# A transformer layer in one kernel: how row maxima are split, where four products stand, and when statistics are taken

**Profile.** One profiled execution on the slowest core, in us unless ns is written; L12 is line 12 of the kernel. 1 busy time (PEld: TensorE's weight loads), 2 busy tenths in 40 slices (PEclk: granted clock), 3 DMA queues, 4 the chain that ended last, 5 costly groups with the idle time before them and its releaser, 6 DMA issues.

```text
span 610.8 us, 10067 instructions
## 1 busy us (share of the span) xinstructions
PE 550.3 (90%) x3586; PEld 234.5 (38%) x3586; DVE 409.0 (67%) x782; ACT 310.6 (51%) x629; POOL 240.6 (39%) x200
## 2 busy tenths in 40 slices
PE   0698987997989999999999999999998999998867
PEld 0443534533433343343343343343343333343432
DVE  5889686768877677677677677677567712522562
ACT  0832535212246667567566667667556565652330
POOL 4004656524565655655655655655401100100100
PEclk9799899798999999999999999999999999999997
DMA  9912123241612243413213217242400030101011
GB/s 311 381 72 78 53 83 116 79 165 40 170 60 80 78 123 114 146 53 117 75 53 115 76 54 251 78 122 79 147 1 2 2 137 31 41 18 47 7 69 69
DMA packets 43601, 57.95 MB, mean 95 GB/s; under 512 B 3526, under 2 KB 34374, under 8 KB 42528
## 3 DMA queue, kind: packets, MB, share of 16 engines
q1 hardware_dynamic: 42972, 57.21, 28.5%
q10 hardware_dynamic: 580, 0.11, 0.1%
HBM read 32.01 MB, written 25.17 MB: 94 GB/s over the span
## 4 chain that ended last, share of the span: by engine, by line
PE 65%; DVE 21%; issue 4%; ACT 4%; POOL 3%; DMA 2%; SPq 0%; ACTq 0%; POOLq 0%; DVEq 0%
PE bank L1077 10%; PE bank L977 9%; PE bank L939 9%; PE bank L957 8%; PE bank L1087 8%; PE bank L889 8%; PE bank L899 6%; DVE rmax L830 4%; PE bank L1017 3%; DVE stats L672 3%; DVE mparts L843 2%; PE bank L879 2%; DVE big L687 2%; DVE wl L738 2%; DVE rmax L840 2%
## 5 line engine op out<-in xcount | busy, mean ns | idle before, releaser
L830 DVE TENSOR_REDUCE rmax<-bank 128x1 f32<-128x512 f32 (+3 forms) x384 | 199.3, 552 | 96.3 <-PE bank L957 93.3
L620 ACT ACTIVATE big<-bank 128x512 f32<-128x512 f32 (+3 forms) x384 | 181.6, 492 | 131.9 <-PE bank L939 127.8
L957 PE MATMUL bank<-kst,qst 104*128 104x512 f16 (+3 forms) x384 | 125.4, 330 | 10.2 <-DVE rmax L830 9.8
L939 PE MATMUL bank<-qst,kst 106*128 106x512 f16 (+3 forms) x384 | 125.7, 329 | 3.1 <-ACT big L620 2.8
L515 POOL TENSOR_TENSOR rot<-t,sin_s 64x512 f32<-64x512 f32 x64 | 83.0, 1296 | 80.6 <-ACT t L613 77.7
L1077 PE MATMUL bank<-big,ones 128*32 128x512 f32 (+3 forms) x768 | 81.8, 498 | 0.0
L1087 PE MATMUL bank<-big,rows 128*32 128x512 f32 (+3 forms) x768 | 79.5, 486 | 0.0
L939 PEld LDWEIGHTS bank<-qst,kst 106*128 106x128 f16 x384 | 36.8, 96 | 90.6 <-issue 39.3
L524 POOL TENSOR_TENSOR rhl<-t,rhl 128x512 f16<-128x512 f32 x32 | 37.6, 1175 | 62.2 <-ACT rhl L634 62.2
L957 PEld LDWEIGHTS bank<-kst,qst 104*128 104x128 f16 x384 | 37.8, 98 | 46.7 <-DVE rmax L830 16.1
L534 POOL TENSOR_TENSOR cl<-cf,ch 128x512 f16<-128x512 f32 x16 | 18.8, 1175 | 93.0 <-ACT ch L652 93.0
(11 more groups left out here) (106 smaller groups left out, 698.9 us busy)
## 6 DMA issues: line engine op xcount, KB each, us to landing
spread<-rhl SPq DMA_DIRECT2D x32, 256.0 KB, 2.2
qst<-spread SPq DMA_DIRECT2D x16, 384.0 KB, 3.7
kst<-spread SPq DMA_DIRECT2D x16, 384.0 KB, 3.9
x<-rows SPq DMA_DIRECT2D x4, 1024.0 KB, 4.3
spread<-rhl SPq DMA_DIRECT2D x32, 128.0 KB, 2.1
rows<-in_L_attn_x_dram SPq DMA_DIRECT2D x3, 1024.0 KB, 14.2
xh<-ch SPq DMA_DIRECT2D x4, 512.0 KB, 5.6
xl<-cl SPq DMA_DIRECT2D x4, 512.0 KB, 6.7
```

Source lines behind the costliest of these rows:

```text
L620: nc.scalar.activation(probs[:, st % P_PLACES, h, 0:n], pb[u % 2][:, 0:n], ACT.Exp, scale=EXP_SCALE).then_inc(s_eb, 1)
L830: nc.vector.tensor_reduce(rmax[:, at:at + 1], a_bank(u)[:, 0:n], AX.X, ALU.max, negate=True).then_inc(s_max, 1)
L939: nc.tensor.matmul(pb[u % 2][:, 0:n], kst[0:ROWS_B, g % SETS, h, j * P:(j + 1) * P], qst[0:ROWS_B, g % SETS, h, q0:q0 + n], start=True, st ...
L957: nc.tensor.matmul(a_bank(u)[:, 0:n], qst[0:ROWS_A, g % SETS, h, i * P:(i + 1) * P], kst[0:ROWS_A, g % SETS, h, half * HALF:half * HALF + ...
```

**Timings so far.**

| | us |
|---|---|
| time, median of 3 runs (lowest, highest) | 615.34 (614.55, 616.1) |
| profiled execution, its own time | 612.61 |
| its span in the trace | 610.8 |
| PE busy | 550.3 (90%) |
| DVE busy | 409.0 (67%) |
| ACT busy | 310.6 (51%) |
| POOL busy | 240.6 (39%) |

**Computes.**

```python
x = x + 0.5 * ffn(layernorm(x))
x = x + attn(layernorm(x), w_q, w_k, w_v, w_o)      # 16 heads of 32, rope, block mask (all causal blocks of 64)
x = x + 0.5 * ffn(layernorm(x))
# ffn(x) = layernorm(x, gamma, beta) @ ternary(weight).T + bias
```

**Change tried.** Three things are changed.

1. The 8 maxima of a head are transposed as fp32. ACT then makes the high fp16 part from the bank, and DVE the low part from the bank and the high part; two transfers of one row each replace one of two rows. DVE's two operations on `mparts` go. ACT's copy stands ahead of the step's exponential instead of behind it.
2. Products 4 to 7 of batch 0's last feed-forward step leave the loop. Products 4 and 5 stand between the loop and the output products of batch 1; products 6 and 7 stand behind batch 1's product 3, which moves behind the second set of transposes. Batch 1's last columns go to `ch`, `cl` instead of `xh`, `xl`, and some banks change.
3. Each tile's `bn_stats` stands directly behind the update of that tile; only the aggregation stays where the four had been.

```diff
@@ DVE, after a head's last maximum
-                    link(nc.vector.tensor_tensor(rmax[:, at + 4:at + 8], rmax[:, at + 4:at + 8],
-                                                 rmax[:, at + 8:at + 12], ALU.min))
-                    link(nc.vector.tensor_scalar(mparts[:, s, 0, :], rmax[:, at:at + 8], 1.0 / MAX_SCALE, None, ALU.mult))
-                    nc.vector.scalar_tensor_tensor(mparts[:, s, 1, :], rmax[:, at:at + 8], 1.0 / MAX_SCALE,
-                                                   mparts[:, s, 0, :], ALU.mult, ALU.subtract).then_inc(s_mp, 1)
+                    nc.vector.tensor_tensor(rmax[:, at + 4:at + 8], rmax[:, at + 4:at + 8],
+                                            rmax[:, at + 8:at + 12], ALU.min).then_inc(s_mp, 1)
@@ PE, five steps later
-                    nc.tensor.transpose(max_bank(n)[0:2 * TILES, 0:P // 2].bitcast(F16),
-                                        mparts[:, n % 2, :, :].rearrange("p a t -> p (a t)"),
-                                        ident16[:, :]).then_inc(s_mtr, 1)
+                    nc.tensor.transpose(max_bank(n)[0:TILES, 0:P], rmax[:, A_UNITS * (n % HEADS):A_UNITS * (n % HEADS) + TILES],
+                                        ident[:, :]).then_inc(s_mtr, 1)
@@ ACT, a step later (now ahead of that step's Exp)
-                    nc.scalar.activation(mrows[:, n % 2, :], max_bank(n)[0:2 * TILES, 0:P // 2].bitcast(F16), ACT.Copy).then_inc(s_mrows, 1)
+                    nc.scalar.activation(mrows[:, n % 2, 0, :], max_bank(n)[0:TILES, 0:P], ACT.Copy, scale=1.0 / MAX_SCALE
+                                         ).then_inc(s_mhigh, 1)
@@ DVE, in the same step (ahead of that step's maximum)
+                if e := max_head(k, MAX_PLACE + 1):
+                    n = GH * e[0] + e[1]
+                    dve.wait_ge(s_mhigh, n + 1)
+                    nc.vector.scalar_tensor_tensor(mrows[:, n % 2, 1, :], max_bank(n)[0:TILES, 0:P], 1.0 / MAX_SCALE,
+                                                   mrows[:, n % 2, 0, :], ALU.mult, ALU.subtract).then_inc(s_mrows, 1)
@@ SP
-                    sp.dma_start(qst[MAX_ROW:ROWS_B, g % SETS, h, :], mrows[:, n % 2, :]).then_inc(s_mdma[h], 16)
+                    for a in range(2):
+                        sp.dma_start(qst[MAX_ROW + a:MAX_ROW + a + 1, g % SETS, h, :], mrows[:, n % 2, a, :]).then_inc(s_mdma[h], 16)
@@ DVE, statistics
+            def tile_statistics(bl, r, src):
+                nc.vector.bn_stats(stats[:, 4 * bl + r, :], src[:, r, :]).then_inc(s_link, 1)
+                links[0] += 1
@@ DVE, start
-            ffn_update(0, ...), ffn_update(1, ...), weight_low(0, 0..1), ffn_update(2, ...), weight_low(0, 2..3)
-            ffn_update(3, ...)
-            statistics(0, 0, 3, *ONCE, blocks[0][0])
+            for r in range(4):
+                ffn_update(r, f1_bank[0], blocks[0], s_ffn1[0], s_up1[0])
+                dve.wait_ge(s_up1[0], r + 1)
+                tile_statistics(0, r, blocks[0][0])
+                if r < 3:
+                    weight_low(0, r)
+            gather(0, 0, 3, *ONCE)
+            weight_low(0, 3)
@@ DVE, loop
                         ffn_update(n, f1_bank[1], blocks[1], s_ffn1[1], s_up1[1])
+                        dve.wait_ge(s_up1[1], n + 1)
+                        tile_statistics(n // 4, n % 4, blocks[1][n // 4])
...
-                    if k == F3_STEP[n] + 3:
+                    if n < 4 and k == F3_STEP[n] + 3:
                         ffn_update(n, f3_bank[0], resid[0], s_ffn3[0], s_up3[0])
...
                     attention_update(o[0], o[1])
+                    dve.wait_ge(s_oup[o[0]], o[1] + 1)
+                    tile_statistics(o[1] // 4, o[1] % 4, resid[o[0]][o[1] // 4])
@@ DVE, tail: updates 4 to 7 of batch 0 stand between batch 1's stages
-            statistics(1, 1, 12, *TWICE, resid[1][1])
+            tile_statistics(1, 3, resid[1][1])
+            gather(1, 1, 12, *TWICE)
+            ffn_update(0, f3_bank[1], resid[1], s_ffn3[1], s_up3[1])
             normalize(1, 1, 12, resid[1][1], y3[1][1], s_y3[1])
-            for r in range(4):
-                ffn_update(r, f3_bank[1], resid[1], s_ffn3[1], s_up3[1])
-            for n in range(4, 8):
-                f_low(n, f3[1], xh, xl, s_f3[1], s_fl3[1])
+            ffn_update(1, f3_bank[1], ...); ffn_update(2, f3_bank[1], ...)
+            f_low(4, ...); ffn_update(3, f3_bank[1], ...); f_low(5, ...)
+            ffn_update(6, f3_bank[0], ...); f_low(6, ...); f_low(7, ...); ffn_update(7, f3_bank[0], ...)
@@ PE, tail
+            def late_product(r):
+                if r >= 6:
+                    pe.wait_ge(s_up3[0], r - 1)
+                product(f3_bank[0][r], r, xh, xl, range(9), s_ffn3[0])
+
+            pe.wait_ge(s_fl3[0], 8)
+            late_product(4)
+            late_product(5)
             for r in range(4, TILES):
                 pe.wait_ge(s_oup[1], r - 1)
-                output_products(1, r, range(3 * GROUPS))
+                pe.wait_ge(s_ch, 2 * ALL)
+                output_products(1, r, range(GROUPS))
+                pe.wait_ge(s_cl, 2 * ALL)
+                output_products(1, r, range(GROUPS, 3 * GROUPS))
...
-            for r in range(4):
-                if r == 3:
-                    pe.wait_ge(s_up3[1], 1)
-                product(f3_bank[1][r], r, xh, xl, range(9), s_ffn3[1])
+            for r in range(3):
+                product(f3_bank[1][r], r, ch, cl, range(9), s_ffn3[1])
             pe.wait_ge(s_y3[1], 8)
             for cc in range(CC):
...
                 transposed(y3_bank[1][4 + cc], y3[1][1], cc, s_ytr3[1])
+            pe.wait_ge(s_up3[1], 1)
+            product(f3_bank[1][3], 3, ch, cl, range(9), s_ffn3[1])
+            late_product(6)
+            late_product(7)
             pe.wait_ge(s_fl3[1], 8)
             for r in range(4, TILES):
...
-                product(f3_bank[1][r], r, xh, xl, range(9), s_ffn3[1])
+                product(f3_bank[1][r], r, ch, cl, range(9), s_ffn3[1])
```

More of the change, by code:

```diff
@@ L102, in macaron @@
         ident = sb("ident", [P, P], F32)
-        ident16 = sb("ident16", [P, P], F16)
         ones = sb("ones", [P, P], F32)
@@ L115, in macaron @@
         rmax = sb("rmax", [P, HEADS * A_UNITS], F32)
-        mparts = sb("mparts", [P, 2, 2, TILES], F16)
-        mrows = sb("mrows", [2 * TILES, 2, P], F16)
+        mrows = sb("mrows", [TILES, 2, 2, P], F16)
         hold = sb("hold", [P, 12], F32)
@@ L157, in macaron @@
         x_bank = [[bank[i] for i in (4, 0, 1, 2, 3, 4, 0, 1)], bank[3:5] * 4]
-        y3_bank = [bank[0:2] * 4, [bank[i] for i in (3, 4, 6, 3, 6, 3, 4, 6)]]
-        f3_bank = [bank[0:2] * 4, [bank[i] for i in (4, 6, 3, 4, 3, 4, 6, 3)]]
+        y3_bank = [bank[0:2] * 4, [bank[i] for i in (3, 4, 6, 3, 2, 7, 5, 2)]]
+        f3_bank = [bank[0:2] * 4, [bank[i] for i in (4, 6, 3, 4, 6, 3, 4, 6)]]
         o_bank = [[bank[7]] * 8, [bank[7], bank[2]] * 2 + [bank[7], bank[5]] * 2]
@@ L212, in macaron @@
         s_mtr = sem("s_mtr")
+        s_mhigh = sem("s_mhigh")
         s_mrows = sem("s_mrows")
@@ L323, in macaron @@
         Y3_STEP = [O0_START + 70 + 2 * n for n in range(4)] + [O0_START + 97 + 2 * n for n in range(4)]
-        F3_STEP = [O0_START + 80 + 4 * r for r in range(4)] + [O0_START + 107 + 4 * r for r in range(4)]
+        F3_STEP = [O0_START + 80 + 4 * r for r in range(4)]
         def product_part(starts, k):
@@ L453, in _ @@
                     store(0, F3_STEP.index(k - 7))
[L454 to L457, removed]
+            store(0, 4)
+            store(0, 5)
+            for r in range(4):
+                store(1, r)
+            store(0, 6)
+            store(0, 7)
+            for r in range(4, TILES):
                 store(1, r)
@@ L545, in _ @@
             act.dma_start(bet[:, :], beta).then_inc(s_const, 16)
-            act.dma_start(ident16[:, :], ident16_in).then_inc(s_const, 16)
             act.dma_start(cf[0:1, :], bias).then_inc(s_bias, 16)
@@ L572, in columns3 @@
                 if b:
-                    act.wait_ge(s_ffn3[0], 4 * bl + 4)
+                    act.wait_ge(s_o[1], 4 * bl + 4)
                     act.wait_ge(s_pv, 12 * ALL)
@@ L576, in columns3 @@
                     act.wait_ge(s_fl3[0], n - 3)
-                scale_shift(y3_bank[b][n], xh[:, cc, bl * HALF:(bl + 1) * HALF], f3[b][bl][:, cc, :], s_f3[b])
+                scale_shift(y3_bank[b][n], (xh, ch)[b][:, cc, bl * HALF:(bl + 1) * HALF], f3[b][bl][:, cc, :], s_f3[b])
             def x_high(b, n):
@@ L584, in _ @@
             cc = 0
-            act.wait_ge(s_const, 16 * 4)
+            act.wait_ge(s_const, 16 * 3)
             for n in range(8):
@@ L613, in _ @@
                     nc.scalar.activation(t1[:, n % 2, :], pp[:, :], ACT.Copy).then_inc(s_copy, 1)
+                if e := max_head(k, MAX_PLACE + 1):
+                    n = GH * e[0] + e[1]
+                    act.wait_ge(s_mtr, n + 1)
+                    if n >= 2:
+                        g2, h2 = divmod(n - 2, GH)
```

(82 more changed lines are left out.)

**Estimate beforehand.** It took the loop as bound by TensorE and the tail by waits between engines. 11.9 + 6 - 2 + 1 = about 17 us, with estimated loop terms at two thirds: 615.3 - 15.3 = 600.0 us, range 593.5 to 607.5.

**Outcome.** The edit saved 3.9% of the run time.

The changed kernel takes 591.46 us (median of 4 runs, 590.33 to 592.15) against 615.54 us before (4 runs): a ratio of 0.9609, with a 95% interval of 0.9589 to 0.9628, or 24.1 us less. The profiled execution took 591.55 us, its span is 589.8 us. The two traces differ by 21.0 us.

A forecast was written before the change was run, and what follows sets the result against it.

The forecast's parts named there:

- The tail: After the loop: moving four products into TensorE's waits saves 7.8 + 1.2 + 2.9 = 11.9 us.
- the three terms: In the tail: output products 7.8 us earlier, last four products 1.2 us earlier, their first two 2.9 us shorter when warm.
- the second term: In the tail: fewer late statistics and an earlier ScalarE start let the last four products start about 1.2 us earlier.
- The maxima: In the loop's 32 heads: losing the 1.11 us split on VectorE saves 0.2 us per head, 6 us, less 2 us.
- The 2 us for the transposes: In the loop: 2 us taken back from the maxima's 6 us for fp32 transposes.
- The rival: In the loop: VectorE waits for ScalarE's high half, TensorE loses 0.5 us 32 times, 619.4 us; slower given 0.04.
- The step that failed: At the start and in the loop: statistics spread behind the updates give perhaps 1 us.
- The discount: On the loop: estimated terms counted at two thirds, turning a sum of about 17 us into 15.3 us saved.

**Why the prediction was right on the products and wrong on the statistics.**

The forecast was 600.0 us, in a range of 593.5 to 607.5; the kernel takes 591.46 us against 615.54, 24.1 us less instead of 15.3. The direction held, the size did not: the time lies 2.0 us below the range.

The main cause of the gain is the four feed-forward products that moved out of the full loop into TensorE's waits in the tail: with them put back alone the kernel took 603.34 us, 11.9 us more (11.1 by the traces' spans). The maxima account for 4.7 us (596.2 us with the old split put back) and the statistics for 5.5 us (596.93 us with the statistics put back in blocks of four). Together that is 22.1 of 24.1 us.

- **The tail, forecast at 11.9 us.** It was summed from three terms: 7.8 us as four products leave the full loop, 1.2 us from an earlier start of the last four products, 2.9 us from a clock that no longer falls. By the traces these are 7.65 us (from the transpose of the last head's maxima to the output products, 73.13 us before, 65.48 after), 0.98 us (from there to the last four products, 29.96 to 28.98) and 2.93 us (first two of them, 6.82 to 3.89), 11.5 us in all, so the three terms held; that the forecast and the put-back of the products both come to 11.9 us is in part luck. That the products must stand where TensorE waits is shown by the kernel with all four ahead of the output products: 593.43 us, 2.0 us more. Within the second term, the statistics were forecast to bring 1.3 us; with the statistics put back in blocks VectorE's very last update comes 4.75 us later, of which 4.36 us are lost by the last head, so the tail loses only 0.4 us: three feed-forward products occupy TensorE meanwhile.
- **The clock.** In the trace before, TensorE stood still for 4.08 us, and the granted clock of the following 4 us was 0.50, which is 1.2 GHz of 2.4; with the products put back the same wait gives 0.59 over 4 us. With the products in the wait, the clock is 1.00 up to the last product. "TensorE: Matmul & The Clock Gate" in the Trainium skill, Part 1, names the same two levels, the lower when TensorE idles and the higher after sustained work; the trace agrees.
- **The maxima, forecast at 0.2 us per head, 6 us less 2 us for fp32 transposes.** The net 4 us is about right: 4.7 us by time, and 0.17 us per head in the traces between the fourth and the twenty-sixth head. The 2 us for the transposes had no row behind them; the fp32 transpose takes 273 ns where the old one takes 219 (medians), 1.7 us over 32. The 1.11 us that the forecast took for the old split in each of 32 heads was spent in 27. Short waits of TensorE for a maximum fell from 16 (5.2 us) with the old split put back to 3 (1.6 us). The rival, that VectorE would now wait for ScalarE's high half and hold the maxima, is half true: it does wait, 44.8 us in 30 of 32 heads, but in time that it had free, as the few waits of TensorE show.
- **The step that failed: "statistics spread behind the updates, at the start and in the loop, give perhaps 1 us".** They give 5.5 us. The forecast looked at one head in the middle of the loop, found a wait of 0.16 us for maxima there, and took it for all. A block of four statistics holds VectorE for 2.5 us, and at two heads TensorE's scores have to wait for a maximum that stands behind it. Around the second head TensorE then waits 1.43 us more, and the clock falls to 0.50 for 2 us as well; with that block put back, and one other that held nothing up, the kernel took 594.58 us, 3.1 us more. Around the thirty-first head the wait is 1.78 us instead of 0.36. The rows were there in the trace before (waits of TensorE's scores for a maximum: us in total, times, longest):

  ```profile
  PE bank L957 <- DVE rmax L830: 9.8, 19, 1.8
  ```

  Spread alone in the kernel before, the statistics bring 6.4 us (608.14 us), 3.5 of them at these two heads by its trace, so most of this term needed neither of the others.
- **The discount.** The loop's terms were then counted at two thirds, which took a further 1.7 us from terms that were already too small. With the statistics at 5.5 us and no discount the same sum gives 11.9 + 4 + 5.5 = 21.4 us, or 593.9 us.
- **Open.** 2.0 us of the 24.1 are in none of the three parts put back singly, but that remainder is no larger than what the comparison leaves uncertain. The kernels with a part put back were timed in rounds in which the kernel before took 614.4 us instead of 615.54; if the changed kernel moved by as much, each part is 1.1 us dearer and nothing remains. By the traces' spans the parts are 11.1, 4.1 and 4.7 us of 21.0. The parts also overlap: the clock falls near the second head with the old split of the maxima put back and with the blocks put back, so that loss is counted twice in the sum. The start of the program is a candidate that no run isolates: the granted clock from 22 to 30 us was 0.53 in the trace before and 1.00 in that of the changed kernel, but 0.57 in that of a kernel that starts just as the changed one does.

**What to carry to other kernels.**

When an engine is 98% busy on average, list its longest single waits, not a typical one: here one 2.5 us block of VectorE work at two places out of thirty-two was worth 4.4 us in the traces. Break such a block into pieces that stand directly behind what produces their input. Work that can be done late belongs into the waits of a tail, split over them by their length, where it also keeps TensorE's clock up.

**What the runs showed of the hardware.**

A tiny VectorE operation can cost what a GpSimd operation takes. The old split, 8 elements per row with both tensor inputs in SBUF, took 168 ns at best and 1,114 ns in the median of 32 in the kernel before. There, 27 of the 32 took 1.11 or 1.12 us, and each of these ended within 0.04 us behind the end of a GpSimd operation that ran beside it; the last five took 0.17 us, with GpSimd idle. One that began at 314.33 us took 1.11 us; this GpSimd pair ran beside it:

```profile
312.80 2.62 POOL L515 TENSOR_TENSOR rot<-t,sin_s 64x512 f32<-64x512 f32 x2 [2.32 <-ACT t L613]
```

It ended at 314.33 + 1.11 = 315.44 us, as the pair ended at 312.80 + 2.62 = 315.42. One of the last five, in the same kernel:

```profile
478.52 0.17 DVE L843 SCALAR_TENSOR_TENSOR mparts<-rmax,mparts 128x8 f16<-128x8 f32 x1
```

The new split reads one input from the PSUM bank (shortest, median and longest ns):

```profile
L836 DVE SCALAR_TENSOR_TENSOR mrows<-bank,mrows x32: 261/279/280, 127.8 to 484.8; 8x128 f16<-8x128 f32 x32
```

It never took over 280 ns, though fourteen of the 32 ran beside a GpSimd operation. "SBUF — State Buffer" in the Trainium skill, section "SBUF: two separate sides", says that a VectorE operation with two SBUF inputs and a GpSimd operation that reads SBUF exclude each other for a whole instruction; the trace agrees. So the change did more than move a small operation: it took it out of GpSimd's way. One like it is left: the operation that joins 12 maxima to 8, with both inputs in SBUF, takes 0.50 to 0.89 us in heads 2 to 27 of the changed kernel, beside a GpSimd pair each time, and 0.15 or 0.16 us in the last five, with GpSimd idle.

The clock does not follow the length of one wait alone. It stayed at 1.00 behind 3.37 us of waiting in the changed kernel and fell to 0.50 behind 3.43 us with the statistics put back in blocks, where TensorE had also waited 1.43 us some 7 us earlier; with the old split of the maxima put back it fell behind 3.10 us, where TensorE had waited 0.49 us some 4 us earlier, with 0.83 as the mean from 140 to 150 us.
